# A vision tower of tokens, selective scan and routed FFN on one core: a new head for the input, the tokens and the first layer norm

### What is the reference?

```python
h = tok(x, W)                                   # x: [2, 64, 128, 64] = batch, channel, time, variable
h = h + attn(layernorm(h), ...)
h = h + ffn(layernorm(h), ...)                  # -> [2, 1024, 64]

def tok(x, W):      # windows of 16 rows, every 8; the last row repeated 8 times behind row 127
    patches = pad_edge(x, 8)[:, :, idx, :]      # 16 windows
    xf = rfft(patches over the 16 rows)         # 9 frequencies, real and imaginary
    return concat(xf.real, xf.imag) @ W.T       # [B, V * 16, 64], token order v * 16 + n
def attn(x, ...):   # 1024 tokens of 64 features
    x_int, res = split(x @ W_in)                # 128 and 128
    xc = silu(causal_conv(x_int, 4 taps) + conv_b)
    dl, Bm, Cm = split(xc @ W_x)
    delta = softplus(dl @ W_dt + b_dt)
    y = selective_scan(xc, delta, -exp(A_log), Bm, Cm, D)   # sums along the tokens, 64 states
    return (y * silu(res)) @ W_out
def ffn(x, route, ...):   # 64 groups of 32 tokens, each with one of 16 experts, two layers
    h = relu(x @ Wi.T + bi)
    for l in (0, 1): h = relu(h @ (Ws[l] + Wr[l, e].T) + biases + h)
    return h @ Wo.T + bo
```

### Which lines change?

The input of a batch is loaded with the first 64 time rows on partitions 0 to 63 and the last 64 on partitions 64 to 127 (long contiguous pieces of up to 40 rows), all through SyncE's queue: transform, token weights, batch 0, constants, attention weights, batch 1, FFN weights, experts. Each half also needs 8 rows beyond it: a load for the first, a copy by GpSimd for the repeated last row. The tokens are made tap by tap (16) with four 64x64 blocks: input half by half of the variables. So token, LN1 and xn tiles hold 512 columns, with the two halves of the token order stacked on the partitions. LN1 then has one step for two. The convolution takes four taps of 64 rows instead of two of 128, and three columns (the halo) are copied. Batch 1's taps are placed, by fours, between the steps of batch 0's LN1. The experts come after batch 0's softplus on TensorE and after its scan on VectorE; LN1 of batch 1 comes before batch 0's exponentials on ScalarE. The main parts:

```diff
+        def load_rows(queue, b):
+            halves = x[b].rearrange("c (h t) v -> h c t v", h=2)
+            queue.dma_start(xs[:, b, 0:XH, :], halves[:, :, 0:XH, :]).then_inc(ld[f"s_x{b}0"], 16)
+            queue.dma_start(xs[:, b, XH:T // 2, :], halves[:, :, XH:T // 2, :]).then_inc(ld[f"s_x{b}1"], 16)
+            queue.dma_start(xs[0:CH, b, T // 2:XR, :], x[b, :, T // 2:XR, :]).then_inc(ld[f"s_x{b}2"], 16)
         @block.sync
+            sp.dma_start(dftc[:, :], dft).then_inc(ld["s_dft"], 16)
+            for k in range(4):
+                load_token_weights(sp, k)
+            load_rows(sp, 0)
+            sp.dma_start(cst[:, :], const).then_inc(ld["s_const"], 16)
...
+            load_rows(sp, 1)
+            sp.dma_start(wsh[:, :, :], ws.rearrange("l s h d -> h (l s) d")).then_inc(ld["s_ws"], 16)
         @block.gpsimd
+            for b in range(B):
+                pool.wait_ge(ld[f"s_x{b}1"], 16)
...
+                pool.tensor_copy(xs[CH:128, b, T // 2:XR, :], bc(xs[CH:128, b, T // 2 - 1:T // 2, :], [CH, STRIDE, V])
+                                 ).then_inc(s_xedge, 1)
         @block.scalar
-            square(0, 0)
-            square(0, 1)
-            rstd(0, 0)
-            rstd(0, 1)
-            decay_rates()
-            tokens(1, 0)
+            square(0)
+            rstd(0)
             swish(0)
+            tokens(1)
             softplus(0, 1)
             softplus(0, 0)
-            tokens(1, 1)
+            decay_rates()
+            square(1)
+            rstd(1)
             decay(0)
             rdecay(0)
-            square(1, 0)
-            square(1, 1)
-            rstd(1, 0)
-            rstd(1, 1)
             tail_decay(0)
         @block.tensor
+                for j in range(DM // 4):
+                    for h in range(2):
+                        last = mm(ps[0][0][CH * h:CH * h + CH, 64 * j:64 * j + 64],
+                                  wt[:, CH * j:CH * j + CH], dftc[:, :], start=True, stop=True)
+            def tokens(b, taps_at, parts):
+                if b == 0:
+                    pe.wait_ge(s_weff, 2)
+                for k in range(3 if max(parts) else 1):
+                    pe.wait_ge(ld[f"s_x{b}{k}"], 16)
+                n, first = NP // 4 * len(parts), NP // 4 * parts[0]
+                for t in taps_at:
+                    if t >= STRIDE and parts[-1] == 1:
+                        pe.wait_ge(s_xedge, b + 1)
+                    for h in range(2):
+                        rows = xs[CH * h:CH * h + CH, b, STRIDE * first + t:STRIDE * (first + n - 1) + t + 1:STRIDE, :]
+                        for w in range(2):
+                            last = mm(half(ps[b][0], h)[64 * w:64 * w + 64, V // 2 * first:V // 2 * (first + n)],
+                                      weff[CH * h:CH * h + CH, t, :], rows[:, :, V // 2 * w:V // 2 * w + V // 2],
+                                      start=t == 0 and first == 0, stop=t == PATCH - 1, skip_group_check=True)
+            def centered(b):
+                pe.wait_ge(s_tokA, b + 1)
+                pe.wait_ge(s_tokB, b + 1)
+                if b == 0:
+                    pe.wait_ge(ld["s_const"], 16)
+                else:
+                    pe.wait_ge(s_exc, 8)
+                mm(half(ps[b][1], 0), c_cc, tok[b][:, :], start=True, stop=True).then_inc(s_cc, 1)
+            def conv(b):
+                pe.wait_ge(s_wconv, 1)
+                pe.wait_ge(s_xn, b + 1)
+                for k in reversed(range(KC)):
+                    if k == KC - 2:
+                        pe.wait_ge(s_halo, b + 1)
+                    for c in range(2):
+                        last = mm(half(ps[b][1], c), w_conv[64 * c:64 * c + 64, k, :],
+                                  xn[b][64 * c:64 * c + 64, k:k + HL], start=k == KC - 1, stop=k == 0)
+                last.then_inc(s_xc, 1)
             def experts(k):
+                pe.wait_ge(s_ftrc, 1)
-            keep_warm(12, ps[1][0][:, 0:HL])
+            keep_warm(9, ps[1][0][:, 0:HL])
             token_weights()
-            keep_warm(5, ps[1][0][:, 0:HL])
-            tokens(0, 0)
...
+            keep_warm(6, ps[1][0][:, 0:HL])
+            tokens(0, range(PATCH), [0])
+            tokens(0, range(PATCH), [1])
+            tokens(1, range(0, 4), [0, 1])
+            centered(0)
+            tokens(1, range(4, 8), [0, 1])
+            variance(0)
+            attn_weights()
+            tokens(1, range(8, 12), [0, 1])
             delta_weights()
+            conv(0)
+            residual(0)
+            tokens(1, range(12, 16), [0, 1])
+            delta(0, 1)
+            delta(0, 0)
+            ffn_weights()
             experts(0)
...
             experts(7)
             first_state(0)
             safe_lanes(0)
+            centered(1)
+            variance(1)
             first_state_c(0)
             tail(0)
             general(0)
-            conv(1, 0)
-            conv(1, 1)
+            conv(1)
         @block.vector
             constants()
             token_weights()
+            tokens(0)
             conv_weights()
+            attn_weights()
+            norm(0)
             delta_weights()
+            out_weights()
             routes()
+            tokens(1)
+            steps_sum(0, 1)
+            slowest_rate()
+            steps_sum(0, 0)
+            ffn_weights()
             experts(0)
...
             experts(7)
             counted(0)
             lanes = first_sums(0)
+            norm(1)
             first_state(0)
```

More of the change, by code:

```diff
@@ L53, in tower @@
         cst = sb("cst", [128, C_ALL])
-        xs = sb("xs", [128, B, NP, 4 * V])
-        xlast = sb("xlast", [128, B, V])
+        dftc = sb("dftc", [4 * RIF, 4 * PATCH])
+        xs = sb("xs", [128, B, XR, V])
         early = sb("early", [128, DM * CH])
         wt = early[0:4 * RIF, 0:DM // 4 * CH]
-        weff = sb("weff", [128, 4, 2, DM])
-        wlast = sb("wlast", [128, 2 * DM])
+        weff = sb("weff", [128, PATCH, DM])
         w_in2 = sb("w_in2", [128, 2 * DI])
-        taps = sb("taps", [128, 2, DI])
-        w_conv = sb("w_conv", [128, 2, DI])
+        taps = sb("taps", [128, KC, DI])
+        w_conv = sb("w_conv", [128, KC, DI])
         cb = sb("cb", [128, 1])
@@ L123, in tower, with weff_to, weff_from, windows @@
               for b in range(B)]
[L126 to L132, removed]
+        def weff_to(g):
+            return weff[:, :, :].rearrange("p t (k g j) -> p g t k j", k=4, g=2)[:, g]
+        def weff_from(g):
+            return half(ps[0][0], g).rearrange("p (j k t) -> p t k j", k=4, t=PATCH)
+        def windows(b):
+            return [half(ps[b][0], h)[:, 0:HL // 2].rearrange("p (n v) -> p v n", n=NP // 2) for h in range(2)]
+        def in_order(b):
+            return [tok[b][:, :].rearrange("p (v h n) -> p h v n", h=2, n=NP // 2)[:, h] for h in range(2)]
         def at(b, c):
@@ new lines, in _ @@
+            for k in range(4):
[3 more added lines that the diff above has]
+            for h in range(2):
+                sp.dma_start(w_in2[64 * h:64 * h + 64, :], w_in).then_inc(ld["s_convw"], 16)
+            sp.dma_start(taps[:, :, :], conv_k.rearrange("(a k) d -> a k d", a=1).broadcast_to([128, KC, DI])
+                         ).then_inc(ld["s_convw"], 16)
+            sp.dma_start(cb[:, :], conv_b.rearrange("(p a) -> p a", a=1)).then_inc(ld["s_convw"], 16)
@@ new lines, in _ @@
+            sp.dma_start(wx[:, :], w_x).then_inc(ld["s_attw"], 16)
+            sp.dma_start(wdt[:, :], w_dt).then_inc(ld["s_attw"], 16)
+            sp.dma_start(bdt[:, :], b_dt.rearrange("(p a) -> p a", a=1)).then_inc(ld["s_attw"], 16)
+            load_rows(sp, 1)
+            sp.dma_start(wsh[:, :, :], ws.rearrange("l s h d -> h (l s) d")).then_inc(ld["s_ws"], 16)
+            for k in range(2):
+                sp.dma_start(wi2[:, k, :], wi).then_inc(ld["s_wio"], 16)
+            sp.dma_start(won[:, :], wo).then_inc(ld["s_wio"], 16)
@@ L249, in load @@
                 pool.dma_start(to, src).then_inc(ld[name], 16)
[L250 to L262, removed]
+            pool.wait_ge(ld["s_x01"], 16)
+            load("s_attv", alog[:, :], a_log)
+            load("s_attv", dpar[:, :], d_par.rearrange("(p a) -> p a", a=1))
+            load("s_attv", wout[:, 0, :], w_out)
             load("s_route", rid[:, :], route.rearrange("(a n) -> a n", a=1))
@@ L327, in weights, with tokens, square, rstd @@
             def weights():
-                act.wait_ge(s_weff_mm, 1)
-                for h in range(2):
-                    act.activation(weff_to(h, 0), weff_from(h, 0), ACT.Copy).then_inc(s_weff, 1)
+                act.wait_ge(s_weff_mm, 2)
+                act.activation(weff_to(1), weff_from(1), ACT.Copy).then_inc(s_weff, 1)
             def decay_rates():
-                act.wait_ge(ld["s_attw"], 96)
+                act.wait_ge(ld["s_attv"], 48)
                 step(act.activation(A[:, :], alog[:, :], ACT.Exp))
```

(141 more changed lines are left out.)

116 lines of the change are left out of this document (44 added, 72 removed).

### Where does the old version spend its time?

How to read it: one execution, slowest core, us unless ns; L and a number is a source line. 1 busy time by engine, 2 the same in 40 slices (tenths; PEclk the granted TensorE clock), 3 DMA queues, 4 the chain that set the end, 5 groups by cost and what they waited for, 6 DMA issues and landing times.

```text
span 130.2 us, 2018 instructions
## 1 busy us (share of the span) xinstructions
PE 111.0 (85%) x592; PEld 56.8 (44%) x592; DVE 72.6 (56%) x123; ACT 62.5 (48%) x97; POOL 41.3 (32%) x73
## 2 busy tenths in 40 slices
PE   6939099879999996899976299988699999999992
PEld 2234044424455642333231123345356496477791
DVE  1005002313695699998999995899997341004411
ACT  0302002248363973969799435999116940322310
POOL 6999206400000054467592045468000000000000
PEclk9996558999999999999999959999679975569995
DMA  3999999999980003140413314132200001000011
GB/s 59 165 178 235 271 202 185 205 194 168 290 195 5 0 0 103 61 151 13 164 58 104 121 40 166 38 123 82 79 5 0 0 27 59 0 5 0 5 40 40
DMA packets 16478, 12.48 MB, mean 96 GB/s; under 512 B 3092, under 2 KB 16292, under 8 KB 16468
## 3 DMA queue, kind: packets, MB, share of 16 engines
q1 hardware_dynamic: 13986, 10.39, 34.7%
q10 hardware_dynamic: 1730, 1.21, 4.5%
q0 software_dynamic: 752, 0.75, 3.5%
HBM read 7.63 MB, written 0.52 MB: 63 GB/s over the span
## 4 chain that ended last, share of the span: by engine, by line
PE 53%; DVE 19%; DMA 11%; ACT 9%; issue 5%; ACTq 1%; DVEq 0%
DMA xs<-in_x 11%; PE ps L537 10%; PE ps L703 6%; PE ps L680 6%; PE ps L569 3%; PE ps L654 3%; PE ps L644 3%; PE ps L604 2%; PE ps L648 2%; PE ps L575 2%; PE ps L642 2%; DVE xs L928 2%; PE ps L700 2%; DVE xs L945 2%; PE ps L675 2%
## 5 line engine op out<-in xcount | busy, mean ns | idle before, releaser
L309 POOL COPY wsel<-wexp x32 | 17.8, 595 | 11.8 <-issue 11.7
L537 PE MATMUL ps<-xs,weff 128*128 128x512 f32 x32 | 16.5, 672 | 3.1 <-DMA xs<-in_x 3.1
L537 PEld LDWEIGHTS ps<-xs,weff 128*128 128x128 f32 x32 | 6.7, 218 | 11.6 <-issue 11.6
L342 ACT ACTIVATE tok<-ps 64x512 f32<-64x512 f32 x4 | 4.1, 1028 | 15.6 <-PE ps L537 15.6
L296 POOL TENSOR_TENSOR wrn<-wx,u 128x1024 f32<-128x1024 f32 x2 | 4.2, 2108 | 21.7 <-DVE wexp L873 21.7
L1017 DVE COPY xs<-ps 128x512 f32<-128x512 f32 x6 | 4.1, 690 | 12.3 <-PE ps L689 12.1
L439 ACT ACTIVATE xs<-ps 128x512 f32<-128x512 f32 x8 | 4.8, 596 | 12.7 <-PE ps L680 12.7
L867 DVE COPY tok<-ps 64x448 f32<-64x448 f32 (+2 forms) x6 | 4.1, 737 | 11.3 <-PE ps L537 11.2
L680 PE MATMUL ps<-wsel,xs 128*32 128x128 f32 x256 | 10.0, 305 | 0.0
L720 PE MATMUL ps<-warm 128*128 128x512 bf16 x17 | 7.6, 632 | 1.2 <-DVE warm L816 1.2
L703 PE MATMUL ps<-woT,xs 128*128 128x64 f32 x32 | 8.4, 419 | 0.0
(11 more groups left out here) (154 smaller groups left out, 217.3 us busy)
## 6 DMA issues: line engine op xcount, KB each, us to landing
wsel<-wexp SPq DMA_DIRECT2D x32, 128.0 KB, 2.0
xs<-in_x SPq DMA_DIRECT2D x6, 512.0 KB, 14.8
wrn<-in_L_ffn_Wr SPq DMA_DIRECT2D x4, 512.0 KB, 11.5
xs<-in_x ACTq DMA_DIRECT2D x2, 512.0 KB, 15.0
out_tokens<-xs SPq DMA_DIRECT2D x4, 128.0 KB, 1.7
cst<-shape_constants POOLq DMA_DIRECT2D x1, 257.0 KB, 7.3
early<-in_L_tok_W SPq DMA_DIRECT2D x2, 72.0 KB
early<-in_L_tok_W ACTq DMA_DIRECT2D x2, 72.0 KB
```

What stands on the lines that cost most here:

```text
L309: pool.tensor_copy(wsel[:, bass.ds(i * 4 + k, 1), :, :], wexp[:, bass.ds(picked[k], 1), :, :]).then_inc(s_sel0, 1)
L537: last = mm(half(ps[b][0], k), weff[:, q, :, :], xs[:, b, 8 * k:8 * k + 8, V * q:V * q + V], start=q == 0, stop=q == 3)
```

### What were the times without the change?

| | |
|---|---|
| median of 3 runs | 130.71 us (130.13 to 132.59) |
| the profiled execution (its own time is its span) | span 130.2 us, 2018 instructions |
| busy: TensorE / VectorE / ScalarE / GpSimd | 111.0 / 72.6 / 62.5 / 41.3 us |
| chain that ended last, by engine | PE 53%, DVE 19%, DMA 11%, ACT 9%, issue 5% |
| moved by DMA | 16478 packets, 12.48 MB |

### What was predicted before the run?

The end was taken to hang on one chain through batch 0's attention, now waiting for batch 1's input: experts 7.7 us later, 3 given back, leaving +4.7, what follows unchanged. Forecast 134.5 us, 129.5 to 140.

### Did it help?

Run time went up by 59.5%.

The kernel went from 130.65 us to 208.87 us (medians), 1.595 times the time before, interval 1.583 to 1.606. The forecast was 134.5 us, 129.5 to 140: the direction held, the size missed by 74 us. The profiled execution took 209.0 us, with a span of 207.2. Some executions take over 1.5% longer than the shortest of the same kernel, so where those of a run lie apart, the short ones are named beside the median.

The account below looks back on a forecast made before the run.

Parts of the forecast that it names:

- the rate of the input: SyncE's queue: about 5.5 MB up to batch 1's rows at an estimated 260 GB/s, landing at 22.5 us.
- 130.7 + 4.7: Whole kernel: experts end 7.7 us later, about 3 come back before the product with the reciprocal, leaving +4.7.
- the bonus for long rows: Input loads: longer packets should help, 260 GB/s estimated against 251 and 203 delivered before.
- The serial length behind the input: From batch 1's rows (X) to the last expert add: serial work, experts end at X + 31.3 = 53.8 against 46.1.
- the first piece: Directly behind batch 1's landing: taps, LN1 and convolution, 10.7 us.
- the three pieces behind it: Silus, table load, token copy, softplus 8.5 us; last DVE step, scan, product 2.8; FFN weights, eight expert groups 9.3.
- lost clock: TensorE's idle time before X may lose some clock, as at 16 us; slightly faster input would offset it.
- their term: Behind the scan: FFN weights and eight expert groups, 9.3 us, which before filled TensorE under the softplus.
- The 12 us from the experts to the product: Last expert add to DVE's product with the reciprocal: about 12 us instead of 14.9, giving 3 back.
- what follows is unchanged: From DVE's product with the reciprocal, at 60.96 us before, to the kernel's end: no change.
- That the new order makes batch 0 wait, and costs time behind the wait: TensorE takes batch 1's first four taps before batch 0's centering; experts moved behind the scan; last expert add 7.7 us later.
- That the head gains 7 us: Kernel start: batch 0's rows come earlier in one queue, its tokens ending near 18 us instead of 25.5.

### Why was the prediction wrong?

**Main cause.** The change makes one load of both halves of the input rows, with an access pattern that begins with a dimension of 2. Such loads moved at 44 to 51 GB/s. In stretches where little else moved, the DMA share was 0.13 at 53 to 54 GB/s, the busy time of two of the sixteen engines. The same rows in the same order on the same queue, issued as one load for each half, moved with everything else at 202 to 245 GB/s at a share of 0.96 to 1.07. Batch 1's input landed at 30.8 us instead of 91.9, and the kernel took 147.6 us instead of 208.9. That is 61 of the 78 us, and it is shown by this one edit. Putting one of the two loads on a second queue left the pair's end at 47 us and the kernel at 207 us, so the queue was not the limit. Which engines carried the loads the traces do not name. The Trainium skill, page "DMA: Bandwidth & Descriptors", section "Why a DMA increments its semaphore by 16 and not by 1", says that a load's number of engines is the largest up to 16 that divides the slowest dimension of both its sides; for 2 against 128 that is 2, for 64 against 64 it is 16. The share of 0.13 agrees. By that rule two of sixteen engines give an eighth of the 202 to 245 GB/s, 25 to 31, an estimate from the page and these rows; the 53 to 54 GB/s measured are about twice that, so each of the two moved more than it did beside fourteen others. Why is not shown.

**The step that failed: the rate of the input.** The prediction took the rates of the old loads (251 and 203 GB/s), added something for longer packets (260) and put batch 1 at 22.5 us. It had read the new access pattern for its row length alone. Its own terms add up to 130.7 + 4.7 = 135.4 us, 0.9 above the 134.5 it stated. With the actual 91.9 us in the same sum, and nothing else altered, that gives 135.4 + 69.4 = 204.8 us, against 208.9 measured. Even without the fault, the bonus for long rows was wrong: 10 KB rows moved at 202 to 245 GB/s, no faster than the 1 KB pieces, and batch 1 came at 30.8, 8.3 us late. With that in the sum it gives 143.7 us, against 147.6 measured with the loads split.

**The serial length behind the input was nearly right.** Forecast: 31.3 us from batch 1's rows to VectorE's last addition of expert weights; measured 35.0. The excess is in the first piece, batch 1's first taps (the matmul steps that make the tokens), batch 0's layer norm and its convolution: 14.7 us instead of 10.7, while the three pieces behind it took 7.7, 3.7 and 8.9 against 8.5, 2.8 and 9.3. Some 2.7 us of it are clock: the first four taps ran at a granted clock of 0.50 and took 3.69 us, where the next four took 1.96 at 1.00, and the centering behind them took 2.04 us instead of 1.10 in a run where it had the full clock. The prediction named lost clock but left it at nothing. The experts ran at 0.57 as well, but stayed inside their term.

**The 12 us from the experts to the product were right** (11.4): the product is VectorE's multiplication of batch 0's scan result with the reciprocal. So was "what follows is unchanged", from that product to the end: 68.9 us against 69.2.

**That the new order makes batch 0 wait, and costs time behind the wait, was right.** With the loads split the kernel still took 1.131 times before. Three places of the new order were then undone on the chip, the last only on top of the other two:

- Batch 1's taps stood ahead of batch 0's centering. Without them the ratio fell to 1.088, and the centering began at 27.4 instead of 34.4 us.
- The experts stood behind the scan. Put back alone, they ended 11 us earlier and the product started 4.0 earlier, of which 2.7 were there ahead of the moved work, by an earlier input and a higher clock. With the taps moved behind the experts too, the two shortest executions took 1.047 and 1.057 times before.
- Batch 0's decay rates and exponentials stood behind the token copy and the layer norm of batch 1 on ScalarE. Putting them first as well took the product from 70.2 to 64.8 us and the profiled span from 137.8 to 133.9.

With all three undone 135.1 us were left, 1.032 times before.

**That the head gains 7 us was wrong.** Batch 0's tokens were to end near 18 us instead of 25.5. With split loads and the taps out of the way its centering begins at 27.3 to 28.7 us, 26.8 before. Two waits that the prediction had not seen stand there, by the timeline of the kernel with all four repairs (loads split, and the three above):

```profile
20.95 2.85 PE L553 MATMUL ps<-xs,weff 64*64 64x128 f32 x50 [4.00 <-issue]
15.85 0.71 POOL L268 DMA_DIRECT2D alog<-in_L_attn_A_log  x1 [15.36 <-DMA xs<-in_x]
23.76 0.61 POOL L293 COPY xs<-xs 64x512 f32<-64x512 f32 x1 [0.15 <-POOL carry L285]
24.42 3.69 PE L553 MATMUL ps<-xs,weff 64*64 64x128 f32 x64 [0.62 <-POOL xs L293]
```

GpSimd has its rows at 15.4 but first issues 13 loads and sets three tiles, and copies the repeated last row only at 23.8; the last eight taps of batch 0's second half wait for it. The gap of 4.00 us before the taps of 20.95 has no releaser in the view; it comes where TensorE waits for the small load of the 8 rows, last of the batch.

**What is left after the repairs.** The product starts at 64.8 us against 61.0 before. The convolution is not late (it ends at 39.3 against 39.8), though 1.7 us of it are clock (5.40 us at 0.69 against 3.71 at 1.00). The scan over the softplus results is late: it starts at 50.1 instead of 47.0, behind the last expert add at 49.4 instead of 46.1. The kernel before began its expert groups at 37.1, between the steps of the convolution; here they begin at 43.0, behind the matmuls ahead of the softplus. That weaving them in again would give the rest was not tried.

### What carries over to other kernels?

Read a new load's access pattern for its first dimension before its row length: merging two halves of the partitions into one load with a leading 2 cost some three quarters of the bandwidth, and two loads of 64 partitions on the same queue gave it back. When a kernel stands still while the DMA share is low, ask whether the loads are badly spread before asking how many they are. And where work of two batches is woven into engines that take it in order, follow each engine's order to the first wait on the other batch: here moving the taps gave 6.1 us at the product, moving the experts as well 0.7 more, and ScalarE's order 5.4 more. Look at the granted clock of the same stretch before crediting such a difference to an edit: it hid 2.7 us in one of these runs and lent 1.7 in another.

### What did the runs show of the hardware?

- A load issued behind two slow ones held SyncE's own issue for 22.39 us, against 0.5 to 0.7 us for its neighbours, and delayed everything behind it in the queue.
- A slow load slows others on a second queue: with one big load ahead on ScalarE's queue, the four issues of the token weights took 8.11 us instead of 1.58.
- Loads whose pattern begins with a dimension of 2 kept the DMA share at 0.13, two of sixteen engines, and moved 53 to 54 GB/s; with one load for each half the share was 0.96 to 1.07, at 202 to 245 GB/s.
- Rows of 10 KB were no faster than pieces of 1 KB: 202 to 245 GB/s against 196 to 251, in stretches that carry weights too.
- Four 64x64 blocks of 256 columns took 1.96 us for four taps at a granted clock of 1.00, and 3.69 us for the same work at 0.50, after an idle stretch.
